# Products of a constant mask as a fourth TensorE stream in a two-layer transformer kernel

## The edit

A fourth kind of part is added on TensorE. `fill` multiplies `ident_b` by the constant mask `hide`, 3 x 101 columns in bf16, into columns of a PSUM bank; nobody reads the result. Letter "f" writes columns 208 to 510 of SCO, letter "t" the first 303 columns of TRN. The first fill after a product that others read from that bank waits until they have read it. The TensorE order holds 1116 letters "f" and 125 letters "t": 288 before the part that repeats, 100 in each of its four repeats, 553 after them. The orders of "q", "e" and "l" on TensorE, ScalarE, VectorE and GpSimd are other interleavings of the same parts.

```diff
@@ queries: scores0, turn_probs, last product of a sequence
                 last.then_inc(sc_ps.sem, 1)
+                read_by[SCO] = (sc_ok.sem, sc_ok.at(r, u + 1))
...
                 last.then_inc(pt_ps.sem, 1)
+                read_by[TRN] = (pt_ok.sem, pt_ok.at(r, u + 1))
...
                 last.then_inc(y_ps.sem, 1)
+                read_by[TRN] = (y_ok.sem, y_ok.at(r))
...
+            def fill(letter, bank, free, n):
+                for _ in range(ORDER["PE"].count(letter)):
+                    if bank in read_by:
+                        pe.wait_ge(*read_by.pop(bank))
+                    nc.tensor.matmul(ps[:, bank, free:free + 3 * n], ident_b[:],
+                                     hide[:, 0, None, 0:n].broadcast_to([P, 3, n]), start=True, stop=True)
+                    yield
+
+            def fill_scores(r):
+                yield from fill("f", SCO, AW + BW, (512 - AW - BW) // 3)
+
+            def fill_turned(r):
+                yield from fill("t", TRN, 0, (512 - AW - BW) // 3)
...
+    "f": [("fill_scores", 0)],
+    "t": [("fill_turned", 0)],
...
 ORDER = {
     "PE": (
-        "eeeeeeeeqeeqqeqqqqqqqqqqqqqeqeqqqqeqqqqqqqeqeqqqqqqqeqqqqqeqqqeqqqqqqqeqeeqqqeqqeqqqqeqqqqqqqqqqqqqe"
...
+        "effefffffffffffffffffffffffffffefffffeefffffffffffffffffffffffffffffffffffffffffeffffeeqttteffffffff"
...
+        "qqelqeffllqqqlqlqqllqlqqllqlqqqlqllqeqlffffffqqltttttttttltttlffffffffffffeqqeeqtttttfffffffffffffff"
+        "fffffeqqeqeffffffffffflqqeqlqlffqqqqlqeelqqqleelleeleelleelqeelqeqeqeqqqeqeqqeleelqeqeqqqqlqfflleqqq"
```

More of the change, by code:

```diff
@@ L585, in _ @@
             pe.wait_ge(derived_dve, 2)
+            read_by = {}
             def tiles_T(bank, src):
@@ L974, in later @@
                 yield
-            run("PE", {"early": early_stage, "tile1": second_tile, "queries": queries, "experts": experts, "later": later})
+            def fill(letter, bank, free, n):
[9 more added lines that the diff above has]
+                yield from fill("t", TRN, 0, (512 - AW - BW) // 3)
+            run("PE", {"early": early_stage, "tile1": second_tile, "queries": queries, "experts": experts, "later": later,
+                       "fill_scores": fill_scores, "fill_turned": fill_turned})
         @block.scalar
@@ L1609 @@
-        "eqqeleeqeeqleqqeeqqqleqeqqqqlqqqqqeeqqleqllqqqlqqqqqqqqqqqqqqqqqqlqqllqqqlqqlqqqllqlqqqllqlqqlqqqllq"
-        "lqllqleeelelleeleleleeleleeleeleelleeleleleelellllllllllllllllllllllllllllllllllllll"
+        "effefffffffffffffffffffffffffffefffffeefffffffffffffffffffffffffffffffffffffffffeffffeeqttteffffffff"
+        "fffeqqqtttteffffffffffqqqtttttttffffffffqqqqqqqqqeqqqeeqeqeqqqqqfffeffffffeqqqeqqqqqqqfffffffffffeqe"
+        "eqqqeqqeqqqqefffffqqqqqfqqqqqffffffffqqqqqffffffffqqqqqffqqqqfffffffffffeqeeqfffffffffqqefffeeeqqeeq"
@@ new lines @@
+        "qqeqeqqqeeqqqeeqqeeqqqeeqqeqeeqqqqqeqeqqeqeqeqeqqelqqlqqqqeqfffffffffffffffffqqqqqfffeeqqqqlqqqlqqlq"
+        "elffffeeqleqqlelqqlqqqllqlqqqqqllelqfffffqfflffffqqltttttttttltttlffffffffffffeqqeeqtttttfffffffffff"
+        "fffffffffeqqeqeffffffffffflqqeqlqlffqqqqlqeelqqqleelleeleelleelqeelqeqeqeqqqeqeqqeleelqeqeqqqqlqffll"
+        "eqqqlqqeeffffffqqqqqffffqqqqffffffffffffffqffffeqeeqqqelqeffllqqqlqlqqllqlqqllqlqqqlqllqeqlffffffqql"
+        "tttttttttltttlffffffffffffeqqeeqtttttffffffffffffffffffffeqqeqeffffffffffflqqeqlqlffqqqqlqeelqqqleel"
@@ new lines @@
+        "leeleelleelqeelqeqeqeqqqeqeqqeleelqeqeqqqqlqfflleqqqlqqeeffffffqqqqqffffqqqqffffffffffffffqffffeqeeq"
+        "qqelqeffllqqqlqlqqllqlqqllqlqqqlqllqeqlffffffqqltttttttttltttlffffffffffffeqqeeqtttttfffffffffffffff"
+        "fffffeqqeqeffffffffffflqqeqlqlffqqqqlqeelqqqleelleeleelleelqeelqeqeqeqqqeqeqqeleelqeqeqqqqlqfflleqqq"
+        "lqqeeffffffqqqqqffffqqqqffffffffffffffqffffeqeeqqqelqeffllqqqlqlqqllqlqqllqlqqqlqllqeqlffffffqqltttt"
+        "tttttltttlffffffffffffeqqeeqtttttffffffffffffffffffffeqqeqeffffffffffflqqeqlqlffqqqqlqeelqqqleelleel"
@@ new lines @@
+        "eelleelqeelqeqeqeqqqeqeqqeleelqeqeqqqqlqfflleqqqlqqeeffffffqqqqqffffqqqqffffffffffffffqffffeqeeqqqel"
+        "qeffllqqqlqlqqllqlqqllqlqqqlqllqeqlffffffqqltttttttttltttlffffffffffffeqqeeqtttttfffffffffffffffffff"
+        "feqqeqeffffffffffflqqeqlqlffqqqqlqeelqqqleelleeleelleelqeelqeqeqeqqqeqeqqeleelqeqeqqqqlqfflleqqqlqqe"
+        "effffffqqqqqffffqqqqffffffffffffffqffffeqeeqqqelqeffllqqqlqlqqllqlqqllqlqqqlqllqeqlffffffqqltttttttt"
+        "tltttlffffffffffffeqqeeqtttttffffffffffffffffffffeqqeqeffffffffffflqqeqlqlffqqqqlqeelqqqleelleeleell"
@@ new lines @@
+        "eelqeelqeqeqeqqqeqeqqeleelqqqqqqqtfffffffqqqlqllqqqqlqqttttttfffffffffqqqqqqqqqqttffffffffffffffffff"
+        "ffffffffffffffffflqqllqqlqqlqqqllqlqqqlqlqlqfffllqlfffffffffffffflfeleelffelffeeffffffffffffffffffff"
+        "fefffffffffffffffffffffflffefellffelffeleeleeleellellellelelefffffffffffelelflffffffflffffffffffffff"
+        "ffffffffffffffffffffffffffffffffffffffffffffffffffffffffffffffffffffffffffffffffffffffffflffffffllff"
+        "fffflffffffflfffffffllflfffffffflllfffffffllfflffffffflffflfffflffflffffffffffffffffffffffffffffffff"
@@ L1611 @@
+        "fffffffffffffffffffffffffffflffffffllffffffflffffflffffffflffffffflllffffffflllfflffffffflffflffffff"
+        "fffffffffffffffffffflfffl"
     ),
     "ACT": (
-        "eeeeeeeeeeeqeeqqqqqqeeqqqeeqeqeqqqeqeeqqqeqqeqqeeqqeeqeeqeqqeqqqqqqqeeqeeeeqeqeeeqqeqqeeqeqeeqqeeqee"
-        "eqeeqqqqeqeleqlqqlqqeleqeelqleelleeqllelllellqllllqqqqlqqlqleeqlqleeeelleqlllqqeelleqllqleelleeeeeqe"
-        "qeeeeeqqqlqqqqqlqlleleqqeqqlqlqeleqeellqqeelleelleqllelllqllllqqqqlqqlqleeqlqleeeelleqlllqqeelleqllq"
@@ L1616 @@
[L1616 to L1620, removed]
@@ L1621 @@
-        "llqlllllqqllllqqqlqllleleeleleelellelleelleleelleeeellllllllllllllllllllllllllllllllllllllllllll"
+        "eeeeeeeeeeeqeqeqqqqqeeqqqeeqeqeeeeqqeeqqeeqqqeeqeeqeqeqqqqqqqqqqeeqqeeqeeqqeeeeqqeeqqeeqqeeqeeqeeqqe"
+        "eeqqqqqqeqeleqlqqlqqeleqqeelqlqeelleelleqqeqlllllqllqllqqqqleelqleeqlqeeeqlqleeeqqlqlqqeellqllqeelll"
+        "eelleeeeeeeqqqqleeqelqqlllqeeqqqleelqqeeleeqeqlqlqllqellqlllllqllllqqqqleelqleeqlqeeeqlqleeeqqlqlqqe"
+        "ellqllqeellleelleeeeeeeqqqqleeqelqqlllqeeqqqleelqqeeleeqeqlqlqllqellqlllllqllllqqqqleelqleeqlqeeeqlq"
@@ new lines @@
+        "leeeqqlqlqqeellqllqeellleelleeeeeeeqqqqleeqelqqlllqeeqqqleelqqeeleeqeqlqlqllqellqlllllqllllqqqqleelq"
+        "leeqlqeeeqlqleeeqqlqlqqeellqllqeellleelleeeeeeeqqqqleeqelqqlllqeeqqqleelqqeeleeqeqlqlqllqellqlllllql"
+        "lllqqqqleelqleeqlqeeeqlqleeeqqlqlqqeellqllqeellleelleeeeeeeqqqqleeqelqqlllqeeqqqleelqqeeleeqeqlqlqll"
+        "qellqlllllqllllqqqqleelqleeqlqeeeqlqleeeqqlqlqqeellqllqeellleelleeeeeeeqqqqlqqqqlqlllqqqqlqlqqllqlql"
+        "lqllqlllllqqllqllqleleeeleleleleelelelleelleelleelllllllllllllllllllllllllllllllllllllllllllllll"
@@ L1622 @@
     ),
     "DVE": (
[L1624 to L1633, removed]
+        "eeeeeqqeeqeqeqeqeqeqeeeeeqeqqqeeqqqeqeqqqeqqqeqqeqqqeeqeqqeqeqqeqeqqeqeqqeeqeqqqeqeeqqqqeeeeqeqeeeqe"
@@ new lines @@
+        "qeeqeqqeeeeeqqqeeeeqeqqeqqqeeqeqqeeqeqleqeqllqqqlqqlqeqqleqleqqeqeqeqeqeeqqeeqlqeleeeqllqqeqllqeeqlq"
+        "lqelqeqqleqelqqeeeeqeqeeeeeeeeleeqeeleeqqqeeqeqeeqlleelqeqqlllqlqqllqeqqlqleqqllqelqqleqeqqeeeqeqqee"
+        "qlqeleeeqllqqeqllqeeqlqlqelqeqqleqelqqeeeeqeqeeeeeeeeleeqeeleeqqqeeqeqeeqlleelqeqqlllqlqqllqeqqlqleq"
+        "qllqelqqleqeqqeeeqeqqeeqlqeleeeqllqqeqllqeeqlqlqelqeqqleqelqqeeeeqeqeeeeeeeeleeqeeleeqqqeeqeqeeqllee"
+        "lqeqqlllqlqqllqeqqlqleqqllqelqqleqeqqeeeqeqqeeqlqeleeeqllqqeqllqeeqlqlqelqeqqleqelqqeeeeqeqeeeeeeeel"
@@ L1634 @@
+        "eeqeeleeqqqeeqeqeeqlleelqeqqlllqlqqllqeqqlqleqqllqelqqleqeqqeeeqeqqeeqlqeleeeqllqqeqllqeeqlqlqelqeqq"
+        "leqelqqeeeeqeqeeeeeeeeleeqeeleeqqqeeqeqeeqlleelqeqqlllqlqqllqeqqlqleqqllqelqqleqeqqeeeqeqqeeqlqeleee"
+        "qllqqeqllqeeqlqlqelqeqqleqelqqeeeeqeqeeeeeeeeleeqeeleeqqqeeqeqeeqllqeqqlqqqlllqlqqllqqqllqllqqllqqqq"
+        "qqqqlqlqlleeeelleelleeeeeleleeeleeeeeeeleleelleleeelllllllllllllllllllllllllllllllll"
     ),
     "POOL": (
-        "eeeqeeleleqlelleleqlelleleqlelleleqlelleleqlelleleqlelllqlelllll"
+        "eeeeqeleqleellleqleellleqleellleqleellleqleellleqleelllqllelllll"
```

## The computation

```python
x = _layernorm(x + _L0_attn_ref(x, ...))   # 8 heads over a latent of 32; each query sees its 64 latest keys
                                           # and those that an index score ranks highest, 96 in all
x = _layernorm(x + _L0_ffn_ref(x, ...))    # 8 experts of width 176, two per token, and a shared one of 352
x = _layernorm(x + _L1_attn_ref(x, ...))   # global latent attention, then local attention with a window of 32
x = _layernorm(x + _L1_ffn_ref(x, ...))    # two gated experts of width 128
```

## Where the time went without the edit

| | before |
|---|---|
| median of 3 runs | 1116.34 us (1105.91 to 1117.71) |
| the profiled execution: time, span | 1112.23 us, 1110.5 us |
| mean granted TensorE clock | 0.865 |
| TensorE products: busy, instructions | 914.2 us (82%), 6280 |
| TensorE weight loads: busy | 562.6 us (51%) |
| VectorE, ScalarE, GpSimd: busy | 760.6 us (68%), 569.6 us (51%), 88.6 us (8%) |
| chain that ended last | PE 60%, DVE 19%, ACT 11%, issue 8% |

### Its profile

The page is one execution under the profiler, slowest core; times in us unless marked ns, Lnnn a source line. Parts: engine busy times, 40 slices in busy tenths (PEclk is TensorE's granted clock), DMA queues, the critical chain, the costliest instruction groups (busy, mean ns, idle before and its releaser), DMA issues.

```text
span 1110.5 us, 18458 instructions
## 1 busy us (share of the span) xinstructions
PE 914.2 (82%) x6280; PEld 562.6 (51%) x6280; DVE 760.6 (68%) x2756; ACT 569.6 (51%) x1450; POOL 88.6 (8%) x132
## 2 busy tenths in 40 slices
PE   2569879888989798979988898979897999896544
PEld 1335557545755565555654575546545564454111
DVE  2274766778677977788678867796779774376233
ACT  1445443866357644855295626673576434551441
POOL 0110110101001100110010000110011000000000
PEclk9758869898989899889989998989988995887556
DMA  6020020010000200020002000010002000000000
GB/s 202 0 73 1 15 63 1 1 56 23 1 6 17 63 1 6 2 77 1 1 6 72 7 1 6 16 63 1 6 9 65 1 1 6 1 1 5 1 1 5
DMA packets 12500, 24.50 MB, mean 22 GB/s; under 512 B 4413, under 2 KB 9118, under 8 KB 10870
## 3 DMA queue, kind: packets, MB, share of 16 engines
q1 hardware_dynamic: 12406, 23.31, 6.9%
HBM read 22.12 MB, written 1.18 MB: 21 GB/s over the span
## 4 chain that ended last, share of the span: by engine, by line
PE 60%; DVE 19%; ACT 11%; issue 8%; SPq 1%; DVEq 0%; POOL 0%; DMA 0%; POOLq 0%; ACTq 0%
PE ps L692 6%; PE ps L791 5%; PE ps L811 5%; PE ps L792 4%; PE ps L605 4%; PE ps L704 3%; PE ps L903 3%; PE ps L892 3%; PE ps L739 3%; PE ps L710 2%; PE ps L885 2%; PE ps L726 2%; ACT pr L1159 2%; PE ps L589 1%; DVE rank_in L1263 1%
## 5 line engine op out<-in xcount | busy, mean ns | idle before, releaser
L1063 ACT ACTIVATE probs<-sc,neg_top 128x208 f32<-128x208 f32 (+1 forms) x128 | 56.8, 444 | 134.7 <-DVE neg_top L1366 134.5
L1159 ACT ACTIVATE pr<-ps 128x512 f32<-128x512 f32 x160 | 86.5, 594 | 38.8 <-PE ps L892 35.0
L1073 ACT ACTIVATE probsT<-ps 128x384 f32<-128x384 f32 x96 | 46.9, 489 | 86.0 <-PE ps L726 84.9
L1366 DVE CUSTOM_DVE_ANT_0 sc<-ps,cst 128x208 f32<-128x208 f32 (+1 forms) x128 | 43.9, 343 | 57.1 <-PE ps L710 42.4
L1109 ACT ACTIVATE th<-ps 128x256 f32<-128x256 f32 x112 | 42.8, 382 | 74.2 <-PE ps L792 73.9
L791 PE MATMUL ps<-xfT,w 128*128 128x256 f32 x224 | 76.1, 422 | 1.8 <-DVE hid L1423 1.3
L739 PE MATMUL ps<-probsT,lat_win 80*32 80x128 f32 (+1 forms) x256 | 56.9, 308 | 20.4 <-ACT probsT L1073 20.4
L1356 DVE TENSOR_TENSOR got<-ps,rank_turn 96x512 f32<-96x512 f32 x96 | 65.3, 680 | 8.8 <-PE ps L692 8.6
L792 PE MATMUL ps<-xfT,w 128*128 128x256 f32 x224 | 68.5, 388 | 0.0
L1422 DVE SCALAR_TENSOR_TENSOR th<-th,ps 128x256 f32<-128x256 f32 x112 | 47.0, 419 | 26.2 <-ACT th L1109 24.3
L522 POOL TENSOR_TENSOR rstd<-var_e,cst 128x2 f32<-128x2 f32 x32 | 22.1, 692 | 533.8 <-DVE var_e L1251 533.8
(11 more groups left out here) (266 smaller groups left out, 2078.1 us busy)
## 6 DMA issues: line engine op xcount, KB each, us to landing
hot_low<-idx_dram SPq DMA_DIRECT2D x8, 1024.0 KB, 4.9
hot_high<-idx_dram SPq DMA_DIRECT2D x8, 512.0 KB, 6.9
hot_first<-idx_dram SPq DMA_DIRECT2D x8, 384.0 KB, 3.1
w<-in_w SPq DMA_DIRECT2D x3, 896.0 KB
xa<-in_x SPq DMA_DIRECT2D x8, 128.0 KB, 2.6
out<-fin SPq DMA_DIRECT2D x8, 128.0 KB, 1.8
cst<-in_consts SPq DMA_DIRECT2D x1, 570.0 KB
wpj<-in_wpj SPq DMA_DIRECT2D x1, 352.0 KB
```

Of the source, the lines that this page charges most:

```text
L1063: nc.scalar.activation(probs[:, u % 2, 0:n], sc[:, u % 2, 0:n], ACT.Exp, bias=neg_top[:, u % 2:u % 2 + 1], scale=-1.0, accum_out=total[:, ...
L1159: nc.scalar.activation(pr[:, i % PRS, :], ps[:, C0 + i % 2, :], ACT.Exp, scale=SCALE1)\
```

## Forecast, written ahead of the run

TensorE was taken as mostly full, its clock falling behind waits. Gains of some 25 us in the batches, 8 in the prologue and 10 at the end, about 43 gross, less 12 for fills, net 31: 1085 us, range 1045 to 1122.

## Measured

New time over old: 0.9502, so faster.

The changed kernel takes 1053.84 us (median of 4 runs, 1051.59 to 1054.3) against 1117.03 us before (median of 4, the three runs of the table above and one more); the ratio is 0.9502, with a 95% interval of 0.9456 to 0.9547. The profiled execution took 1054.05 us with a span of 1052.3 us, and the mean granted clock rose from 0.865 to 0.980. The times of the eight outputs divide a span into three stages: up to the first output, five batches in the middle, and the end.

What follows compares the result with a forecast made beforehand.

Steps and rivals of the forecast that it cites:

- counted as nothing: The new order of the streams other than TensorE's was given no effect on the time.
- The clock's price in a batch: Lost TensorE clock in stretches 440-450 and 490-500 us: about 3.6 us a batch can come back, some 25 us overall.
- The fills' cost: In each batch, fills take nearly all idle time and some delay real work: 1.5 us a batch, 12 us in all.
- The prologue: TensorE there is 11.2 us busy in 20 us at clock 0.50; 8 us counted as gain.
- The end: In the last stage TensorE is 7.5 us busy in 20 us at clock 0.50; 10 us counted as gain.
- The way to the other side: Waits come elsewhere than assumed, about half of each batch's fills (6.4 us) delay work: about 1140 us; slower: 0.16.

## Afterwards

### Why the prediction was right, and what it had wrong

The forecast was 1085 us, 31 us less than before, in a range of 1045 to 1122; measured were 1053.84 us, 63 us less. Between the two profiled executions it is 58.2 us: 8.4 up to the first output, 21.8 in the five batches from there to the sixth, 28.0 from the sixth to the last. The main cause is the clock: the fills hold TensorE's granted clock at 0.980, where it is 0.839 without them, and in the new order that is worth 75.6 us. The direction and the mechanism were right, and the size was half of the truth.

- **The clock is the cause.** The prediction said that TensorE's clock falls behind each wait and that the fills would hold it up. With every fill taken out of the changed kernel it took 1129.44 us at a mean granted clock of 0.839; with them it takes 1053.84 us at 0.980. That is 75.6 us for the fills in this order. With the same 1241 instructions, each 3 columns wide instead of 303, it took 1137.52 us at 0.829, so the instructions and their weight loads by themselves do not hold the clock. The Trainium skill, in "TensorE: Matmul & The Clock Gate", Part 1, says of the clock that "the default state is throttled, and activity releases the throttle"; these three runs agree, with 0.98 for wide fills and 0.83 for narrow ones.
- **The new order was counted as nothing; that is the step that failed.** By itself it is slower: 1.0175 of the kernel before (1.0068 to 1.0282). But up to the seventh output the fills paid only with it. The old order with 1011 fills at its own waits, kept off banks that are still to be read, had a granted clock of 0.99 from the first output to the sixth, where it was 0.94, and took 119.4 us a batch, where it took 119.2; the new order went from 119.0 us a batch without fills to 114.8 with them. Only in the stretch from the seventh output to the last did the order not matter: 85.8 us without fills in either order, 72.9 with them in the old one and 72.8 in the new one. Over the whole run the fills without the order give 0.991, the order without the fills 1.018, the two 0.950. On the chain of waits, TensorE has 347.2 of 595.8 us of the five batches in the old order and 411.0 of 594.8 us in the new one, both without fills. That fits; that this share is the reason is argued and not shown.
- **The clock's price in a batch** was worked out as lost clock times busy share in two stretches of one batch, 3.6 us. In the new order it was 4.2 us on average (119.0 less 114.8; 0.5 to 7.1 in single batches); in the order from whose trace it was read it was nothing. So the nearness is in part luck: the new order without fills had a lower clock there, 0.90 for 0.94, and so more to win. A TensorE that is busy at the lower clock is not yet one that sets the end: in the old order eight transposes that took 1.89 us on the chain did fall to 1.03, but the next ones started 4.93 us after VectorE's step ahead of them, where it had been 4.94, since they waited for a copy by ScalarE that itself stood behind VectorE.
- **The fills' cost** was taken as 1.5 us a batch, 12 us in all, because 12.8 us of fills nearly filled 10.8 us of idle time. (The 12 us count eight batches, the 25 us of gain seven.) No such cost showed in the middle: with fills of 150 columns, at the same clock of 0.99, a batch took 115.2 us and not less. The argument weighed totals; what counts is where each fill stands. That the cost exists was shown by the old order with the fills put ahead of the same parts as in the new one: 1194.28 us, 134.4 a batch.
- **The prologue** was given 8 us, and the first output came 8.4 us earlier. This agreement is an accident: without fills the new order gives it 28.3 us later than the old one, with TensorE full at half clock (20.00 of 20 us busy at 0.50 from 120 to 140 us), and the fills take 36.7 off that.
- **The end** was given 10 us and gained 28.0, the largest miss in us. One stretch of 20 us near its end was priced (7.5 us busy at 0.50), and not the one from 920 us, where TensorE was busy for 17.48 of 20 us, also at 0.50. The new order alone gives 10.1 us (182.5 against 192.6), all of it between the sixth and the seventh output; the fills give 17.9 more, 13.0 of them behind the seventh. Without the 392 fills behind the last part of the queries the end was 13.1 us longer.
- **The way to the other side** (the waits come elsewhere than the order assumes, fills delay work, about 1140 us) did not happen in the changed kernel, whose fills wait 2.7 us in all for their banks. It did happen with the fills put into the old order ahead of the same parts.

What stays open: fills that wait for no bank were placed once in the old order, by the trace of the kernel without them, and not again by a trace with them, so a better placement there is not excluded; they stand on its chain for 7.3 us of the five batches, which may hide a small gain. Nor was it tried on which engine the new order matters. Each stage was read from one profiled execution.

### What to carry to other kernels

Products that nobody reads can raise TensorE's clock; they buy time where the path that sets the end runs through TensorE, and they cost time where they stand ahead of work that could run or wait themselves for a bank. Read from the chain of waits, stage by stage, what releases the work behind TensorE's slow products before pricing the clock. An order of work and a filler made for it have to be judged together: here the fills alone gave about 1%, the order alone cost time, and together they gave 5%. The width of a fill is to be tried stage by stage: here fills of 150 columns gave a clock of 0.99 in the middle, as those of 303 did, but 0.83 at the end, where 303 gave 0.98.

### What the runs showed of the hardware that was not expected

- A TensorE that the profile shows as busy all the time can stay at the lower level: in the new order without fills the granted clock was 0.50 for the whole stretch from 120 to 140 us, with 20.00 of 20 us busy in products of the kernel's own work (their ends are modelled by the profile). In the same stretch of the changed kernel, which holds other work in part, it was 1.00 with 18.44 us busy. The table in "TensorE: Matmul & The Clock Gate", Part 1, of the Trainium skill gives the upper level as the state of a busy array; here the busy time of the profile does not tell which level it is, and the measurement decides.
- 1241 weight loads with 3-column products left the clock where it is with no fills at all: 0.829 against 0.839.
